# Inverse norms of queries and keys as one power on GpSimd, in a fused cross-attention and feed-forward kernel

## The chip, the cores and the metric

The kernel runs on one core of a Trainium2 chip. The metric is device time in microseconds (us) of one execution. The core has five engines with queues of their own, which meet through semaphores: TensorE (PE in the rows), VectorE (DVE), ScalarE (ACT), GpSimd (POOL) and SyncE (SP), which issues most transfers.

## What is computed

The model takes x, 8 sequences of 128 tokens of width 128, through four stages, each added to x: cross-attention, a mixture of 8 experts, an mLSTM stage with relative positions, and six layers of local attention with a gated feed-forward network. The change lies in the last stage, of which this is the part that matters:

```python
def l2norm(t):
    return t / jnp.maximum(jnp.linalg.norm(t, axis=-1, keepdims=True), 1e-12)
...
def attn_layer(x, Wqkv, qs, ksc, Wo):
    b, n, _ = x.shape
    qkv = x @ Wqkv
    q, k, v = jnp.split(qkv, 3, -1)
    sh = lambda t: t.reshape(b, n, HEADS, DIM_HEAD).transpose(0, 2, 1, 3)
    q, k, v = (sh(q), sh(k), sh(v))
    q = l2norm(q) * qs
    k = l2norm(k) * ksc
    ...
    q = q * cos * scale + rotate_half(q) * sin * scale
    inv = 1.0 / scale
    k = k * cos * inv + rotate_half(k) * sin * inv
    out = local_attention(q, k, v)
```

`local_attention` multiplies the scores by QK_SCALE = 8, masks them to a band of 32 tokens and takes a softmax. There are 16 heads of 64.

## The kernel before

The kernel is written by hand, engine by engine: each engine's queue is the order of the Python code of its block, and every dependence is a semaphore. The first three stages are not touched but for three constants. The last stage runs for each of six layers over two groups of four sequences. A pass of `half_layer` (12 in all, of which 10 stand in a loop) handles the attention of four sequences, batches j = 0 to 3, and beside it the feed-forward part of the group before. The number u counts sequences over all passes; work for u + 1 and u + 2 is done ahead.

For one sequence n the way of queries and keys is as follows. TensorE projects them into four PSUM banks (`project_qk`; two banks of queries, two of keys). ScalarE squares each bank (`squares`, line 637). VectorE multiplies each bank with the rotary tables (`rotary`, lines 1027 and 1030), sums the squares per head into `d_ss`, 128 tokens x 32 numbers, 16 of queries and 16 of keys (`square_sums`, line 1037), and bounds them below (`floor`, line 1042). ScalarE takes a logarithm (line 657, into `d_n1`) and an exponential of minus one half of it (line 659), a first guess of the inverse norm in `d_rn`. VectorE refines it by three instructions (lines 1048, 1050 and 1052; the rows call `d_n1` and `d_n2` alike d_n) and makes `d_rq`, the queries' part times QK_SCALE (line 1057). GpSimd adds the two halves of the rotation (`rotate`, line 439) and multiplies the keys by their inverse norms, two instructions for two banks (`scale_keys`, line 448). TensorE transposes queries and keys (`transposed`, at helper line 1225; tiles 0 and 2 are queries, 1 and 3 keys, and the keys wait for semaphore `rot_k`), engines copy them out, and `scores` multiplies them. The queries are not scaled in place: VectorE takes the maximum of the scores (line 1062), multiplies it by `d_rq` (line 1065, `nb`), and ScalarE's exponential (line 666) uses `d_rq` as scale and `nb` as bias. GpSimd then multiplies the probabilities by the inverse of their sums (`scale_probs`, line 433; the inverses `rsum` come from VectorE's line 1085), and TensorE transposes them (`probs_transposed`, also line 1225).

Where the norms of u + 1 stand in each queue: in batches 0, 1 and 3 ScalarE makes its two passes behind the exponentials of banks 0 and 1 of u, VectorE refines behind the inverse sums of banks 0 and 1, and GpSimd scales the keys behind `scale_probs` of banks 0 and 1. In batch 2 ScalarE makes them ahead of all exponentials, VectorE refines behind two maxima and a gate of the feed-forward part (`ffn_gate`, line 1114), and GpSimd scales the keys ahead of `scale_probs`. `d_rn` and `d_rq` have two buffers each, `d_ss` has one.

Of the kernel before, what the change touches and what calls it, by code (L numbers as in the profile page):

```python
# [49 lines left out]
LN_SHIFT = 20  # L50
# [5 lines left out]
def rotary_constants():  # L56
# [30 lines left out]
def program(nc, x_t, ctx_t, ctx, idx_t, wa, cols, rows, consts, e_w1, e_w2, e_b2, wr, gate_w, rpe,  # L87
            w_qkv, w_o, w_1, w_2, out):
    stack = ExitStack()
    with stack:  # L90
        def sb(name, shape, dt=F32):
            return stack.enter_context(nc.sbuf_tensor(name, shape, dt))
# [20 lines left out]
        eps_col, one_col, shift_col = fix[:, 0:1], fix[:, 1:2], fix[:, 2:3]  # L113
# [259 lines left out]
        def _(pool):  # L373
# [117 lines left out]
        def _(act):  # L491
# [23 lines left out]
            act.wait_ge(sem("fix_ready"), 4)  # L515
# [163 lines left out]
            norms(0, 0)  # L679
# [5 lines left out]
            def half_layer(hl, first=False, last=False):  # L685
                for j in range(G):
# [14 lines left out]
                    if j == 2:  # L701
                        norms(u + 1, 1 - par)
# [5 lines left out]
                    if more and j != 2:  # L708
                        norms(u + 1, 1 - par)
# [36 lines left out]
        def _(dve):  # L746
# [30 lines left out]
            dve.memset(shift_col, 0.5 * LN_SHIFT * math.log(2.0)).then_inc(sem("fix_ready"), 1)  # L777
# [256 lines left out]
            def square_sums(n, cs):  # L1034
                for c in cs:
# [8 lines left out]
            def norms(n, par):  # L1044

                dve.wait_ge(sem("rn_guess"), n + 1)
                rn = d_rn[par][:, :]
                dve.scalar_tensor_tensor(d_n2[:, :], rn, -0.5, rn, ALU.mult, ALU.mult).then_inc(sem("rn_step"), 1)
                dve.wait_ge(sem("rn_step"), 2 * n + 1)
                dve.tensor_tensor(d_n2[:, :], d_n2[:, :], d_ss[:, :], ALU.mult).then_inc(sem("rn_step"), 1)  # L1050
                dve.wait_ge(sem("rn_step"), 2 * n + 2)
                dve.scalar_tensor_tensor(rn, d_n2[:, :], 1.5, rn, ALU.add, ALU.mult).then_inc(sem("rn"), 1)  # L1052
                dve.wait_ge(sem("rn"), n + 1)
                if not (isinstance(n, int) and n < 2):

                    dve.wait_ge(sem("p"), 4 * (n - 1))
                dve.tensor_scalar(d_rq[par][:, :], d_rn[par][:, 0:DH], QK_SCALE, None, ALU.mult).then_inc(sem("rq"), 1)

            def maxima(u, par, *cs):
                for c in cs:  # L1060
# [3 lines left out]
                    dve.wait_ge(sem("rq"), u + 1)  # L1064
                    dve.scalar_tensor_tensor(nb[:, c, :], mx[:, c, :], -1.0, heads(d_rq[par][:, :])[:, c // 2, :, c % 2],  # L1065
# [62 lines left out]
            norms(0, 0)  # L1128
# [4 lines left out]
            def half_layer(hl, first=False, last=False):  # L1133
                g = (hl - 1) % NG
                for j in range(G):
                    u, par = G * hl + j, j % 2
                    more = not (last and j == G - 1)
                    if j == 2:
# [8 lines left out]
                        norms(u + 1, 1 - par)  # L1147
# [3 lines left out]
                    else:  # L1151
# [10 lines left out]
                        if more:  # L1162
                            norms(u + 1, 1 - par)
# [56 lines left out]
        def _(pe):  # L1220
# [21 lines left out]
            pe.wait_ge(sem("fix_ready"), 4)  # L1242
# [532 lines left out]
```

## Time and profile before

| | us |
|---|---|
| median of 3 runs | 1455.23 |
| lowest and highest run | 1449.88, 1459.55 |
| span of the profiled execution | 1452.6 |

The profile is of one execution; its span runs from its first to its last instruction, and the page gives no other time for that execution. Times in rows are us from the start of the span unless marked ns. A row of a timeline gives the start, the time until the last of its instructions ended, the engine, the line, the operation with its tile and its sources, the count, and in brackets how long the engine was idle before and who ended that. `ar`, `con` and `fix` are the large areas of SBUF that most tiles are cut from, `bank` is PSUM.

### The profile page before, as it was taken

Reading aid. Unit: us, or ns where it says so; the run is one execution under the profiler, and the core shown is the slowest. Engines: PE = TensorE matmul, PEld = TensorE weight load, DVE = VectorE, ACT = ScalarE, POOL = GpSimd, SP = SyncE. Lnnn points to the kernel's source line nnn. Section 1 sums busy time; section 2 is a strip of 40 time slices with the busy share of each in tenths; the row PEclk is TensorE's granted clock in tenths of the full one; section 3 lists DMA queues with packets and bytes.
Section 4 is the critical chain, followed back from the end, with each engine's and each line's share of the span. In section 5 each row is a group of like instructions: output and inputs, shape, how many; then the busy total and the mean of one; then the engine's idle time right before and its main releaser. Section 6 shows DMA issues by size and latency. Waiting matters only on the chain.

```text
span 1452.6 us, 34428 instructions
## 1 busy us (share of the span) xinstructions
PE 1260.0 (87%) x12362; PEld 783.0 (54%) x12362; DVE 1058.4 (73%) x2164; ACT 881.6 (61%) x2720; POOL 717.0 (49%) x743
## 2 busy tenths in 40 slices
PE   5997999599767799888889898888988988899975
PEld 3884676457534455555555555545555555555542
DVE  5664434446868888787988878798888878798862
ACT  4662112133436777687777768677776768777771
POOL 6777700400026665556564655566555555656440
PEclk8886999899979999999999999999999999999997
DMA  4221201013300000010000200001000200000000
GB/s 143 59 55 52 74 29 58 0 65 130 124 0 2 2 2 2 3 55 21 1 3 1 74 2 1 3 7 69 1 2 2 74 3 1 3 1 30 1 2 14
DMA packets 25734, 42.62 MB, mean 29 GB/s; under 512 B 3686, under 2 KB 18028, under 8 KB 24828
## 3 DMA queue, kind: packets, MB, share of 16 engines
q1 hardware_dynamic: 21468, 32.05, 6.3%
q0 software_dynamic: 4128, 8.46, 2.2%
q8 instruction: 120, 1.97, 0.5%
q14 instruction: 18, 0.15, 0.0%
HBM read 31.58 MB, written 0.52 MB: 22 GB/s over the span
## 4 chain that ended last, share of the span: by engine, by line
PE 44%; DVE 26%; issue 11%; ACT 11%; POOL 6%; DVEq 1%; DMA 0%; POOLq 0%; SPq 0%; ACTq 0%
PE bank L1222 38%; ACT ar L666 7%; PE bank L1225 7%; DVE ar L1027 4%; DVE ar L1030 4%; DVE mx L1062 3%; POOL ar L433 2%; DVE d_ss L1037 2%; POOL ar L439 2%; DVE ar L1114 2%; POOL ar L448 2%; DVE ar L1070 1%; DVE nb L1065 1%; ACT ar L637 1%; ACT ar L493 1%
## 5 line engine op out<-in xcount | busy, mean ns | idle before, releaser
L1222 PE MATMUL bank<-ar 64*32 64x64 f32 (+7 forms) x9208 | 539.7, 257 | 36.4 <-issue 11.1
L1222 PEld LDWEIGHTS bank<-ar 64*32 64x32 f32 (+2 forms) x9208 | 365.8, 127 | 205.2 <-issue 165.8
L666 ACT ACTIVATE ar<-bank,nb,d_rq 128x128 f32<-128x128 f32 x768 | 341.8, 464 | 121.4 <-DVE nb L1065 121.2
L1225 PE MATMUL bank<-con,ar 128*128 128x128 f32 x1832 | 272.9, 293 | 94.3 <-POOL ar L433 34.1
L433 POOL TENSOR_TENSOR ar<-ar,rsum 128x512 f32<-128x512 f32 x192 | 197.3, 1039 | 308.8 <-DVE rsum L1085 308.8
L1225 PEld LDWEIGHTS bank<-con,ar 128*128 128x128 f32 x1832 | 219.7, 150 | 174.3 <-issue 60.4
L493 ACT ACTIVATE ar<-bank 128x512 f32<-128x512 f32 (+1 forms) x426 | 244.8, 607 | 98.2 <-PE bank L1222 57.2
L1222 PE MATMUL bank<-ar,d_xs 128*128 (+1 forms) x576 | 271.2, 608 | 4.3 <-issue 4.2
L439 POOL TENSOR_TENSOR ar<-ar 128x512 f32<-128x512 f32 x192 | 238.5, 1276 | 26.0 <-DVE ar L1030 25.9
L666 ACT ACTIVATION_READ_ACCUMULATOR ar<-bank,nb,d_rq 128x1 f32 x768 | 161.7, 211 | 0.0
L1222 PEld LDWEIGHTS bank<-ar,d_xs 128*128 128x128 f32 x576 | 103.3, 193 | 105.3 <-issue 104.5
L1062 DVE TENSOR_REDUCE mx<-bank 128x4 f32<-128x512 f32 x192 | 131.1, 683 | 26.1 <-PE bank L1222 26.1
L1027 DVE TENSOR_TENSOR ar<-bank,d_tab 128x512 f32<-128x512 f32 x192 | 131.1, 683 | 25.0 <-ACT ar L637 25.0
L448 POOL TENSOR_TENSOR ar<-ar,d_rn 128x512 f32<-128x512 f32 x96 | 103.7, 1102 | 81.5 <-DVE d_rn L1052 81.5
L387 POOL DMA_INDIRECT ar<-rpe,idx x128 | 122.5, 957 | 42.0 <-issue 42.0
L1030 DVE TENSOR_TENSOR ar<-bank,d_tab 128x512 f32<-128x512 f32 x192 | 130.8, 681 | 0.0
L637 ACT ACTIVATE ar<-bank 128x512 f32<-128x512 f32 x192 | 111.5, 607 | 29.3 <-PE bank L1222 24.2
L1037 DVE TENSOR_REDUCE d_ss<-ar 128x8 f32<-128x512 f32 x192 | 121.2, 674 | 0.0
L425 POOL COPY d_xs<-xn 64x128 f32 (+1 forms) x48 | 14.0, 292 | 134.8 <-DVE xn L765 123.5
L1070 DVE COPY ar<-bank 128x512 f32<-128x512 f32 x96 | 62.6, 682 | 24.1 <-PE bank L1225 22.5
L570 ACT ACTIVATE ar<-bank,b_b 128x512 f32<-128x512 f32 x32 | 22.0, 687 | 91.4 <-PE bank L1222 91.4
L1085 DVE RECIPROCAL rsum<-sums 128x4 f32<-128x4 f32 x192 | 31.4, 172 | 58.0 <-ACT ar L666 57.7
(173 smaller groups left out, 1153.2 us busy)
## 6 DMA issues: line engine op xcount, KB each, us to landing
ar<-w_qkv SPq DMA_DIRECT2D x6, 1536.0 KB, 7.3
ar<-ar SPq DMA_DIRECT2D x16, 512.0 KB, 2.9
ar<-e_w SPq DMA_DIRECT2D x16, 256.0 KB, 3.1
ar<-w_o SPq DMA_DIRECT2D x6, 512.0 KB, 3.8
ar<-rpe,idx POOLq DMA_INDIRECT x128
ar<-w SPq DMA_DIRECT2D x6, 341.0 KB
ar<-w SPq DMA_DIRECT2D x6, 128.0 KB
xt<-x_t SPq DMA_DIRECT2D x1, 512.0 KB, 3.7
```

Source lines behind the costliest of these rows:

```text
L433: pool.tensor_tensor(probs[:, c], probs[:, c], r, ALU.mult).then_inc(sem("p_scaled"), 1)
L439: pool.tensor_tensor(d_qk[:, c, :], d_t1[:, c, :], d_t2[:, c, :], ALU.add).then_inc(sem("rot_sum"), 1)
L448: pool.tensor_tensor(k, k, r, ALU.mult).then_inc(sem("rot_k"), 1)
L493: return act.activation(dst, src, ACT.Copy)
L637: act.activation(d_sq[:, c, :], f32v(c), ACT.Square).then_inc(sem("sq"), 1)
L666: e = act.activation(probs[:, c, i, :], bank[4 + c][:, i * S:(i + 1) * S], ACT.Exp, bias=nb[:, c, i:i + 1], scale=rq[:, c // 2, i, c % 2:c ...
L1027: dve.tensor_tensor(d_t1[:, c, :].rearrange("p (h d) -> p h d", d=DD), f32v(c).rearrange("p (h d) -> p h d", d=DD), table(0).unsqueeze(1). ...
L1030: dve.tensor_tensor(d_t2[:, c, :].rearrange("p (h z d) -> p h z d", z=2, d=DD // 2), src[:, :, ::-1, :], table(1).rearrange("p (z d) -> p ...
L1037: dve.reduce_sum(d_ss[:, 8 * c:8 * c + 8], d_sq[:, c, :].rearrange("p (h d) -> p h d", d=DD), AX.X) \
L1062: dve.reduce_max(mx[:, c, :], bank3(4 + c, 4), AX.X).then_inc(sem("mx"), 1)
L1222: return pe.matmul(dst, lhs_t, rhs, start=start, stop=stop, **kw)
L1225: return pe.transpose(dst, src, ident[0:src.shape[0], 0:src.shape[0]])
```

## The change

In `scale_keys` GpSimd raises `d_ss` to the power -0.5 and writes `d_rn` at once, by a product-like instruction of two inputs whose second is a tile of constants, `d_half`. ScalarE's `norms` (two instructions) and VectorE's `norms` (four) are gone with their tiles. QK_SCALE moves into the query part of the rotary tables, which the host makes, so that `d_rn` serves where `d_rq` did. The waits move: GpSimd waits for `ss_floor`, and, before it overwrites a buffer of `d_rn`, for the exponentials that read it (`p`); VectorE waits for `rn` before it writes new sums into `d_ss`; lines 1061 and 666 of before wait for or read `d_rn`.

```diff
-    for n, z in enumerate((scale, f(1.0) / scale)):
+    for n, z in enumerate((scale * f(QK_SCALE), f(1.0) / scale)):
...
+            pool.memset(d_half[:, :], -0.5).then_inc(sem("half_ready"), 1)
...
+            def norms(n, parity):
+
+                pool.wait_ge(sem("ss_floor"), n + 1)
+                if not (isinstance(n, int) and n < 2):
+
+                    pool.wait_ge(sem("p"), 4 * (n - 1))
+                pool.tensor_tensor(d_rn[parity][:, :], d_ss[:, :], d_half[:, :], ALU.pow) \
+                    .then_inc(sem("rn"), 1)
+
             def scale_keys(n, parity):
 
+                norms(n, parity)
                 pool.wait_ge(sem("rn"), n + 1)
...
-            def norms(n, par):
-
-                act.wait_ge(sem("ss_floor"), n + 1)
-                act.activation(d_n1[:, :], d_ss[:, :], ACT.Ln, scale=2.0 ** LN_SHIFT).then_inc(sem("ss_log"), 1)
-                act.wait_ge(sem("ss_log"), n + 1)
-                act.activation(d_rn[par][:, :], d_n1[:, :], ACT.Exp, bias=shift_col, scale=-0.5).then_inc(sem("rn_guess"), 1)
...
-                rq = heads(d_rq[par][:, :])
+                rq = heads(d_rn[par][:, 0:DH])
...
             def square_sums(n, cs):
+                if not (isinstance(n, int) and n == 0) and cs[0] == 0:
+
+                    dve.wait_ge(sem("rn"), n)
...
-            def norms(n, par):
-
-                dve.wait_ge(sem("rn_guess"), n + 1)
-                rn = d_rn[par][:, :]
-                dve.scalar_tensor_tensor(d_n2[:, :], rn, -0.5, rn, ALU.mult, ALU.mult).then_inc(sem("rn_step"), 1)
-                dve.wait_ge(sem("rn_step"), 2 * n + 1)
-                dve.tensor_tensor(d_n2[:, :], d_n2[:, :], d_ss[:, :], ALU.mult).then_inc(sem("rn_step"), 1)
-                dve.wait_ge(sem("rn_step"), 2 * n + 2)
-                dve.scalar_tensor_tensor(rn, d_n2[:, :], 1.5, rn, ALU.add, ALU.mult).then_inc(sem("rn"), 1)
-                dve.wait_ge(sem("rn"), n + 1)
-                if not (isinstance(n, int) and n < 2):
-
-                    dve.wait_ge(sem("p"), 4 * (n - 1))
-                dve.tensor_scalar(d_rq[par][:, :], d_rn[par][:, 0:DH], QK_SCALE, None, ALU.mult).then_inc(sem("rq"), 1)
...
-                    dve.wait_ge(sem("rq"), u + 1)
-                    dve.scalar_tensor_tensor(nb[:, c, :], mx[:, c, :], -1.0, heads(d_rq[par][:, :])[:, c // 2, :, c % 2],
+                    dve.wait_ge(sem("rn"), u + 1)
+                    dve.scalar_tensor_tensor(nb[:, c, :], mx[:, c, :], -1.0, heads(d_rn[par][:, 0:DH])[:, c // 2, :, c % 2],
```

On GpSimd, in batch 2 of the loop's pass, the keys stand ahead of the probabilities (lines 439, 448 and 433 of before are 437, 456 and 431 in the changed file, and 445 is the power). Before:

```order
L439 TENSOR_TENSOR ar<-ar 128x512
L443 REGISTER_ALU
L448 TENSOR_TENSOR ar<-ar,d_rn 128x512 x2
L433 TENSOR_TENSOR ar<-ar,rsum 128x512 x2
L422 REGISTER_ALU
```

Now:

```order
L437 TENSOR_TENSOR ar<-ar 128x512
L441 REGISTER_ALU
L445 TENSOR_TENSOR d_rn<-d_ss,d_half 128x32
L456 TENSOR_TENSOR ar<-ar,d_rn 128x512 x2
L431 TENSOR_TENSOR ar<-ar,rsum 128x512 x2
```

The power has come in between the rotation and the key products. In batch 3 the probabilities of banks 0 and 1 come first; in batches 0 and 1 the order is the same. Before:

```order
L433 TENSOR_TENSOR ar<-ar,rsum 128x512 x2
L448 TENSOR_TENSOR ar<-ar,d_rn 128x512 x2
L422 REGISTER_ALU
L425 ISA
L425 COPY d_xs<-xn 64x128
```

Now:

```order
L431 TENSOR_TENSOR ar<-ar,rsum 128x512 x2
L445 TENSOR_TENSOR d_rn<-d_ss,d_half 128x32
L456 TENSOR_TENSOR ar<-ar,d_rn 128x512 x2
L420 REGISTER_ALU
L423 ISA
L423 COPY d_xs<-xn 64x128
```

Here the power stands behind the probabilities and ahead of the keys. On VectorE, in batch 1, the four instructions stood between the inverse sums of bank 1 and the maximum of bank 2. Before:

```order
L1042 TENSOR_SCALAR d_ss<-d_ss 128x32
L1085 RECIPROCAL rsum<-sums 128x4
L1046 REGISTER_ALU
L1048 SCALAR_TENSOR_TENSOR d_n<-d_rn 128x32
L1049 ISA
L1050 TENSOR_TENSOR d_n<-d_n,d_ss 128x32
L1051 REGISTER_ALU
L1052 SCALAR_TENSOR_TENSOR d_rn<-d_n,d_rn 128x32
L1057 TENSOR_SCALAR d_rq<-d_rn 128x16
L1062 TENSOR_REDUCE mx<-bank 128x4
L1065 SCALAR_TENSOR_TENSOR nb<-mx,d_rq 128x4
```

Now:

```order
L1041 TENSOR_SCALAR d_ss<-d_ss 128x32
L1069 RECIPROCAL rsum<-sums 128x4
L1046 TENSOR_REDUCE mx<-bank 128x4
L1049 SCALAR_TENSOR_TENSOR nb<-mx,d_rn 128x4
L752 SCALAR_TENSOR_TENSOR ln_t<-ln_y 128x512
```

The maximum follows the inverse sums directly.

## Rows read from the trace of the kernel before

**Rows 1.** The page: busy us, share of the span, count of instructions by engine.

```profile
PE 1260.0 (87%) x12362; PEld 783.0 (54%) x12362; DVE 1058.4 (73%) x2164; ACT 881.6 (61%) x2720; POOL 717.0 (49%) x743
```

**Rows 2.** The page: the chain that ended last, share by engine.

```profile
PE 44%; DVE 26%; issue 11%; ACT 11%; POOL 6%; DVEq 1%; DMA 0%; POOLq 0%; SPq 0%; ACTq 0%
```

**Rows 3.** Tile d_rn: ns min/median/max; then who waited for it, us, times.

```profile
L659 ACT ACTIVATE d_rn<-d_n,fix x48: 321/321/323, 426.8 to 1388.8; 128x32 f32<-128x32 f32 x48
L1048 DVE SCALAR_TENSOR_TENSOR d_n<-d_rn x48: 184/872/876, 427.2 to 1390.6; 128x32 f32<-128x32 f32 x48
L1052 DVE SCALAR_TENSOR_TENSOR d_rn<-d_n,d_rn x48: 191/191/193, 427.6 to 1391.0; 128x32 f32<-128x32 f32 x48
...
  POOL ar L448: 81.5, 48
  PE bank L1225: 27.1, 32
```

**Rows 4.** Timeline of PE, 757 to 842 us: transposes of probabilities and keys.

```profile
771.97 1.91 PE L1225 MATMUL bank<-con,ar 128*128 128x128 f32 x16
...
791.36 1.07 PE L1225 MATMUL bank<-con,ar 128*128 128x128 f32 x8 [1.05 <-POOL ar L448]
792.88 0.63 PE L1225 MATMUL bank<-con,ar 128*128 128x128 f32 x4 [0.46 <-POOL ar L448]
...
812.90 0.66 PE L1225 MATMUL bank<-con,ar 128*128 128x128 f32 x4 [0.45 <-POOL ar L433]
813.90 1.97 PE L1225 MATMUL bank<-con,ar 128*128 128x128 f32 x16 [0.34 <-POOL ar L433]
...
832.32 1.66 PE L1225 MATMUL bank<-con,ar 128*128 128x128 f32 x12 [0.96 <-POOL ar L448]
```

**Rows 5.** Timeline of POOL, 757 to 842 us.

```profile
765.93 1.04 POOL L433 TENSOR_TENSOR ar<-ar,rsum 128x512 f32<-128x512 f32 x1 [1.17 <-DVE rsum L1085]
...
788.55 1.04 POOL L433 TENSOR_TENSOR ar<-ar,rsum 128x512 f32<-128x512 f32 x1 [1.21 <-DVE rsum L1085]
790.17 2.56 POOL L448 TENSOR_TENSOR ar<-ar,d_rn 128x512 f32<-128x512 f32 x2 [0.58 <-DVE d_rn L1052]
...
809.80 2.04 POOL L448 TENSOR_TENSOR ar<-ar,d_rn 128x512 f32<-128x512 f32 x2 [4.73 <-DVE d_rn L1052]
811.80 2.04 POOL L433 TENSOR_TENSOR ar<-ar,rsum 128x512 f32<-128x512 f32 x2
...
814.59 0.29 POOL L427 COPY d_xs<-xn 64x127 f32 x1 [0.17 <-POOL d_xs L425]
...
829.60 1.04 POOL L433 TENSOR_TENSOR ar<-ar,rsum 128x512 f32<-128x512 f32 x1 [0.72 <-DVE rsum L1085]
831.22 2.04 POOL L448 TENSOR_TENSOR ar<-ar,d_rn 128x512 f32<-128x512 f32 x2 [0.58 <-DVE d_rn L1052]
```

**Rows 6.** POOL's groups by form: busy us, mean ns of one, idle before.

```profile
L439 POOL TENSOR_TENSOR ar<-ar 128x512 f32<-128x512 f32 x192 | 238.5, 1276 | 26.0 <-DVE ar L1030 25.9
L433 POOL TENSOR_TENSOR ar<-ar,rsum 128x512 f32<-128x512 f32 x192 | 197.3, 1039 | 308.8 <-DVE rsum L1085 308.8
...
L393 POOL TENSOR_TENSOR d_tab<-con,row 128x128 f32<-128x128 f32 x6 | 2.7, 449 | 0.1
...
L403 POOL TENSOR_TENSOR c_z<-c_gw 128x8 f32<-128x8 f32 x2 | 0.4, 194 | 0.0
```

**Rows 7.** Timeline of DVE, 757 to 842 us.

```profile
788.77 0.87 DVE L1048 SCALAR_TENSOR_TENSOR d_n<-d_rn 128x32 f32<-128x32 f32 x1 [0.29 <-ACT d_rn L659]
...
806.58 0.18 DVE L1042 TENSOR_SCALAR d_ss<-d_ss 128x32 f32<-128x32 f32 x1
...
807.39 0.16 DVE L1065 SCALAR_TENSOR_TENSOR nb<-mx,d_rq 128x4 f32<-128x4 f32 x1
...
811.25 0.18 DVE L1085 RECIPROCAL rsum<-sums 128x4 f32<-128x4 f32 x1 [0.64 <-ACT ar L666]
...
813.19 0.67 DVE L1065 SCALAR_TENSOR_TENSOR nb<-mx,d_rq 128x4 f32<-128x4 f32 x1
```

More of the change, by code:

```diff
@@ L49 @@
 NORM_FLOOR = 1e-24
-LN_SHIFT = 20
 HIDDEN_BANKS = ((5, 4), (0, 1), (2, 3))
@@ L112, in program @@
         fix = sb("fix", [P, 4])
-        eps_col, one_col, shift_col = fix[:, 0:1], fix[:, 1:2], fix[:, 2:3]
+        eps_col, one_col = fix[:, 0:1], fix[:, 1:2]
         ident16 = sb("ident16", [P, P], BF16)
@@ L252, in program @@
         d_rn = [sb(f"d_rn{n}", [P, 2 * DH]) for n in range(2)]
-        d_n1 = sb("d_n1", [P, 2 * DH])
-        d_n2 = sb("d_n2", [P, 2 * DH])
-        d_rq = [sb(f"d_rq{n}", [P, DH]) for n in range(2)]
+        d_half = sb("d_half", [P, 2 * DH])
         bank = [stack.enter_context(nc.psum_tensor(f"bank{n}", [P, N], F32)) for n in range(8)]
@@ L448, in scale_keys @@
                     pool.tensor_tensor(k, k, r, ALU.mult).then_inc(sem("rot_k"), 1)
+            pool.wait_ge(sem("half_ready"), 1)
             pool.wait_ge(sem("xn"), LN_D + 1)
@@ L514, in _ @@
             act.preload_act_table_set(TABLES)
-            act.wait_ge(sem("fix_ready"), 4)
+            act.wait_ge(sem("fix_ready"), 3)
             act.wait_ge(sem("consts_loaded"), 48)
@@ L678, in _ @@
             squares(0, range(4))
-            norms(0, 0)
             qkt_out(0, (0,))
@@ L700, in half_layer @@
                         act.preload_act_table_set(TABLES)
-                    if j == 2:
-                        norms(u + 1, 1 - par)
                     exps(u, par, 0)
@@ L707, in half_layer @@
                     exps(u, par, 1)
-                    if more and j != 2:
-                        norms(u + 1, 1 - par)
                     if j == 1 and not first:
@@ L776, in _ @@
             dve.memset(one_col, 1.0).then_inc(sem("fix_ready"), 1)
-            dve.memset(shift_col, 0.5 * LN_SHIFT * math.log(2.0)).then_inc(sem("fix_ready"), 1)
             for n in range(2):
@@ L1127, in _ @@
             floor(0)
-            norms(0, 0)
             for t in (2, 3):
@@ L1146, in half_layer @@
                         maxima(u, par, 1)
-                        norms(u + 1, 1 - par)
                         ot_out(u - 1, j - 1)
@@ L1161, in half_layer @@
                         sums_out(u, 1)
-                        if more:
-                            norms(u + 1, 1 - par)
                     if j == 2 and not first:
@@ L1241, in _ @@
             pe.wait_ge(sem("x_loaded"), 16)
-            pe.wait_ge(sem("fix_ready"), 4)
+            pe.wait_ge(sem("fix_ready"), 3)
             stage_ln(LN_A)
```

## The prediction

> **What bounds the kernel now.** I read the page's busy shares first. No engine is full: TensorE (PE) is busy 87% of the 1452.6 us, VectorE (DVE) 73%, ScalarE (ACT) 61%, GpSimd (POOL) 49% [rows 1]. The chain that ended last changes engine all the time, PE 44%, DVE 26%, ACT 11%, POOL 6% [rows 2]. So a change is worth what it does to the hand-overs between engines, not the busy time that it takes away. The attention and feed-forward stage is 12 passes of `half_layer` with four batches (j = 0 to 3) each; its 48 exponentials of the norms start from 426.8 to 1388.8 us [rows 3], 962 / 47 x 4 = 81.9 us a pass.
>
> The view of the tile `d_rn`, the inverse norms, says who depends on them [rows 3]. POOL stood idle 81.5 us for them, once in each of the 48 batches, before it multiplies the keys (line 448). PE in turn waited 27.1 us in 32 places for that product, before it transposes keys. So the norms lie on the path, but in some batches only. The timelines of one pass (757 to 842 us) say which: PE's queue shows in j = 1 waits of 1.05 and 0.46 us for line 448, in j = 3 one of 0.96 us, in j = 2 waits of 0.45 and 0.34 us for line 433 (which in this batch stands behind the keys), and none in j = 0, where 16 transposes follow without a gap at 771.97 [rows 4].
>
> **What goes, what comes.** In each batch two ACT passes (0.32 us for the exponential) and four small DVE instructions go; the first of these takes 0.87 us in the median, though 0.18 at its fastest [rows 3]. One POOL instruction comes, a power on 128x32 numbers; call its time p. It stands right ahead of the two key products, and POOL must see it finished before them: as between line 425 and line 427, 0.17 us [rows 5]. What p is decides the result, and the trace of before has no power in it.
>
> **Price of p.** POOL's two-input products take 0.194 us for 8 columns, 0.449 for 128 and 1.039 for 512 [rows 6]. From 128 to 512 that is (1.039 - 0.449) / 384 = 1.54 ns a column, 0.049 us for 32 columns; 0.194 less 8 columns leaves 0.18 us that each instruction pays. The lower end is a power as cheap as one product: 0.18 + 0.05 = 0.23 us. It can't be less, since it reads the same two inputs. For the upper end there is no row. A power needs a logarithm and an exponential, worked out in arithmetic; if each step costs as much as one pass over 32 columns, 27 steps are 0.18 + 27 x 0.049 = 1.5 us, 100 steps 5.1 us. I take 1.5, an estimate; the number of steps is my choice, at the lower part of the range because the nearest rows are the cheap products. Both ends are kept.
>
> **j = 0: nothing.** POOL is free of its probabilities at 765.93 + 1.04 = 766.97 [rows 5]. PE comes to the keys behind eight of its 16 transposes, at about 771.97 + 0.95 = 772.9 [rows 4]. With p, the 0.17 and one product of 1.04, the first keys are ready at 768.2 + p. PE's queue hides a power of up to 4.7 us; beyond that the rest shows.
>
> **j = 1: p - 0.93.** The sums of squares are ready by 788.77, when DVE's refining starts [rows 7], but POOL is at line 433 until 788.55 + 1.04 = 789.59 [rows 5], and in the new order the power stands behind that. The products end at 789.59 + p + 0.17 + 2.04 = 791.80 + p, today at 790.17 + 2.56 = 792.73 [rows 5]. PE waits for them.
>
> **j = 3: p - 0.41.** POOL is free at 829.60 + 1.04 = 830.64; the products end at 832.85 + p, today at 831.22 + 2.04 = 833.26 [rows 5]. PE waits here too [rows 4]. So in both batches the change removes a wait of about 0.58 us [rows 5] and puts p + 0.17 in its place.
>
> **j = 2: p - 1.40.** Here POOL is idle 4.73 us until the norms come at 809.80 [rows 5], because DVE has other work between the floor (806.58 + 0.18 = 806.76) and its refining [rows 7]. The power can run from 806.8, key products end about 809.0 + p, and line 433 no longer queues behind them: its second product starts when the sums are there (811.25 + 0.18 [rows 7]), is done at 812.5, and PE's 0.45 and 0.34 us go, 0.79 in all. Against this stands a cost. DVE's instruction with two SBUF inputs waits while POOL works: the one at 788.77 takes 0.87 us instead of 0.18 and ends at 789.64, just after POOL's product at 789.59; that at 813.19 takes 0.67 and ends at 813.86, as POOL's pair from 811.80 does at 813.84 [rows 5, 7]. The maxima's product (line 1065) is ready at 807.39 [rows 7], in the middle of the power: it is held until 806.8 + p, which is p - 0.6 for a p over 0.6, and everything behind it in DVE's queue with it, the last feed-forward gate first, for which PE waits. Together p - 0.6 - 0.79.
>
> The Trainium skill says the same of the hold (SBUF — State Buffer, "Who interferes with whom"): a VectorE instruction with two SBUF inputs and a GpSimd instruction that reads SBUF exclude each other, whichever starts first, for the whole instruction. The trace agrees, 0.87 against 0.18 us. By it the long power also holds VectorE, and the sum is the one below; without it j = 2 would be -0.79 and the sum at p = 1.5 would be 12 x (0.57 + 1.09 - 0.79) = +10 us.
>
> **Sum.** (p - 0.93) + (p - 0.41) + (p - 1.40) = 3p - 2.74 us a pass, times 12 passes. At p = 1.5: 1.76 x 12 = +21 us. The profiled span becomes 1452.6 + 21.1 = 1473.7; the span is 2.6 us under the median of the runs, 1455.23, which is kept: 1476.3 us. What I cost at nothing: ACT's 0.32 and its logarithm (ACT waits for DVE's line 1065 right after), the new wait of DVE for `rn` ahead of its next sums (the power is over long before: the keys of j = 1 are done at 792.73), the preset of `d_half` (once, at the start), and DVE's four instructions, since what DVE does next needs PE's key transposes. If that last cover is gone the result is the low end below.
>
> **Rivals.**
> - *The power is cheap* (p about 0.3). For it: POOL's time goes with what it reads, 1.04 us for a product of 512 columns but 1.28 us for a sum of two full streams [rows 6], so arithmetic may hide behind the reads. Against it: no row shows more than one operation. Then j = 1 gives -0.63, j = 3 -0.11, j = 2 -0.79: 12 x -1.53 = -18 us, 1437. It decides below p = 0.46, where the sum, with j = 2 at -0.79, is 2p - 2.13 = -1.21 a pass (1%). If DVE's earlier start in j = 1 and j = 3 also carried through (it could go on at 788.77, where its refining begins [rows 7], and not as POOL's products start, at 790.17 [rows 5]), 12 x 2 x 1.4 = 34 us would be the most, 1421. A rule of the Trainium skill would lead there (GPSIMD Engine Reference, "Performance versus the Vector engine"): from three operations an element on, a body issues about three a cycle, at 1.2 GHz; 27 operations on 32 columns would by that page be an estimate of 0.24 us beside the fixed part. No trace here shows it.
> - *One wait for another* (p about 0.9): 3p - 2.74 is zero, 1455. The removed wait and the power are equal. For it: the waits of 0.58 us [rows 5] that go are short, so a power of moderate cost uses up all that they give. Against it: it needs p to fall into a narrow stretch.
> - *A chain of dependent steps* (p about 2.8: 27 steps at twice a pass): 12 x (8.4 - 2.74) = +68 us, 1523. For it: a step that needs the one before it can't overlap it, and a polynomial is made of such steps. Against it: the cheapest rows, 0.19 us for a whole product [rows 6], are far from it. The Trainium skill has a rule for it (GPSIMD Engine Reference, "Performance pitfalls for Q7 kernels"): dependent fp32 steps cost 4 cycles each; 27 of them on 32 columns are by that page an estimate of 2.9 us. No trace here shows it either. Its tail is open: past p = 4.7 j = 0 pays as well, so p = 5 is over +147 us, about 1600.
>
> **How the numbers follow.** A measurement of this kernel can tell about 1%, 14.6 us. The forecast is p between 1.3 and 2.5, +14 to +57 us, 1469 to 1512 for this case alone: chance 0.30, point 1476. The chain of steps, p over 2.5: 0.20. Equal waits, p from 0.46 to 1.3: 0.25. The cheap power: 0.25. So slower 0.50, within 1% 0.25, faster 0.25. The range reaches from 1430 (the cheap power with a part of DVE's earlier start) to 1595 (p near 4.8), which leaves out 1 in 20 below and about 1 in 8 above.
>
> **What would show it.** The duration of the power in the changed trace, first of all, against 1.5 us. Then: POOL's idle time ahead of line 448's successor, 81.5 us before, down to the 0.17 us gaps; PE's waits for the key products longer by p - 0.9 in j = 1 and p - 0.4 in j = 3, none in j = 0; the 0.45 and 0.34 us in j = 2 gone; DVE's maxima product in j = 2 held until the power ends. I am wrong if the power takes under 1 us, or if passes change by something other than 3p - 2.74.

## The result and the profile after

The changed kernel takes 1655.89 us (median of 4 runs, 1653.69 to 1656.93), the kernel before 1454.71 us in 4 runs beside it (1449.88 to 1459.55): a ratio of 1.137, with a 95% interval of 1.134 to 1.140. It is slower by 201 us, and its time lies well above the 1595 us at which the predicted range ended. The profiled execution took 1654.88 us, its span 1653.1.

The page of the changed kernel gives this to set beside [rows 1, 2]: busy us by engine with instruction counts, and the share of each engine in the chain that ended last, then the chain by line.

```profile
PE 1308.5 (79%) x12362; PEld 830.7 (50%) x12362; DVE 1003.5 (61%) x1971; ACT 859.5 (52%) x2624; POOL 977.1 (59%) x792
...
POOL 35%; PE 31%; issue 18%; DVE 11%; ACT 3%; POOLq 1%; DMA 0%; DVEq 0%; SPq 0%; ACTq 0%
...
PE bank L1202 21%; POOL d_rn L445 16%; PE bank L1205 9%; POOL ar L437 9%; POOL ar L431 6%; POOL ar L456 4%; DVE ar L1026 2%; DVE ar L1023 2%; ACT ar L668 1%; DVE mx L1046 1%; DVE d_ss L1036 1%; ACT ar L646 1%; DVE ln_y L760 1%; DVE ar L786 1%; DVE ar L1059 1%
```

VectorE and ScalarE have less to do, as the change says: 193 and 96 instructions fewer, 54.9 and 22.1 us of busy time. GpSimd has 49 more and 260.1 us more, and its share of the chain goes from 6% to 35%, 16% of it in the power at line 445 alone. PE has the same 12,362 matmuls as before, but they take 48.5 us longer.

The view of the tile `d_rn` answers to [rows 3] (ns shortest, median, longest; first and last start in us; then what its engine waited for ahead of it and who waited for it, in us and times).

```profile
L1049 DVE SCALAR_TENSOR_TENSOR nb<-mx,d_rn x192: 161/163/874, 439.2 to 1609.5; 128x4 f32<-128x4 f32 x192
L445 POOL TENSOR_TENSOR d_rn<-d_ss,d_half x48: 5436/5437/5976, 421.8 to 1583.8; 128x32 f32<-128x32 f32 x48
...
  DVE d_ss L1041: 30.1, 13
...
  PE bank L1205: 165.1, 36
...
  POOL ar L456: 1.8, 10
```

The power takes 5.44 us, 3.6 times the 1.5 us of the forecast and a little above the 5.1 us that stood as its upper bound. GpSimd's idle time ahead of the key products is gone as forecast (81.5 us before, 1.8 now); against that it now stands idle 30.1 us in 13 places for the sums of squares, ahead of the power. PE's waits for the key products have grown from 27.1 to 165.1 us. Between the first and the last of the 48 powers lie 1162 us, 98.9 us a pass where there were 81.9 [rows 3]: 17.0 x 12 = 204 us. The stage of the passes holds the whole loss.

The timelines of one pass show it in order (start, duration, engine, line, count, then in brackets the idle time before it and what ended it). First PE, for [rows 4]: batches 3, 0, 1 and 2 of the pass.

```profile
923.30 2.82 PE L1205 MATMUL bank<-con,ar 128*128 128x128 f32 x12 [5.86 <-POOL ar L456]
926.05 1.98 PE L1202 MATMUL bank<-ar 128*64 128x128 f32 x16
...
948.40 1.09 PE L1205 MATMUL bank<-con,ar 128*128 128x128 f32 x8 [0.99 <-POOL ar L456]
...
972.40 2.79 PE L1205 MATMUL bank<-con,ar 128*128 128x128 f32 x12 [6.49 <-POOL ar L456]
...
997.06 3.88 PE L1205 MATMUL bank<-con,ar 128*128 128x128 f32 x20 [2.89 <-POOL ar L431]
```

Then GpSimd, for [rows 5], in the same stretch.

```profile
915.69 1.04 POOL L431 TENSOR_TENSOR ar<-ar,rsum 128x512 f32<-128x512 f32 x1 [0.72 <-DVE rsum L1069]
916.69 5.44 POOL L445 TENSOR_TENSOR d_rn<-d_ss,d_half 128x32 f32<-128x32 f32 x1
922.20 2.04 POOL L456 TENSOR_TENSOR ar<-ar,d_rn 128x512 f32<-128x512 f32 x2
...
965.16 5.97 POOL L445 TENSOR_TENSOR d_rn<-d_ss,d_half 128x32 f32<-128x32 f32 x1
...
988.45 5.44 POOL L445 TENSOR_TENSOR d_rn<-d_ss,d_half 128x32 f32<-128x32 f32 x1 [2.52 <-DVE d_ss L1041]
993.97 2.04 POOL L456 TENSOR_TENSOR ar<-ar,d_rn 128x512 f32<-128x512 f32 x2
995.97 2.04 POOL L431 TENSOR_TENSOR ar<-ar,rsum 128x512 f32<-128x512 f32 x2
```

And VectorE, for [rows 7].

```profile
918.80 0.16 DVE L1049 SCALAR_TENSOR_TENSOR nb<-mx,d_rn 128x4 f32<-128x4 f32 x1
...
965.15 0.69 DVE L752 SCALAR_TENSOR_TENSOR ln_t<-ln_y 128x512 f32<-128x512 f32 x1
...
989.00 0.16 DVE L1049 SCALAR_TENSOR_TENSOR nb<-mx,d_rn 128x4 f32<-128x4 f32 x1
```

Three things are to be read here. In batches 1 and 3 PE stands still for longer than a whole power: 6.49 us beside the 5.97 of batch 1, 5.86 beside the 5.44 of batch 3. In batch 2 it waits 2.89 us, not for the keys but for the probabilities of line 431, which in this batch stand behind the power and both key products on GpSimd. And the waits leave a second trace: the 12 key transposes of batch 3 take 2.82 us, where the same 12 took 1.66 [rows 4]. The view by windows says why (us, length, then busy us and count of PE, PEld, DVE, ACT, POOL, then the granted TensorE clock as a part of 2.4 GHz, DMA share, GB/s). First the changed kernel, the wait in batch 3 and the 29 matmuls behind it:

```profile
917.44:923.30 5.86, 0.00 (x1) 0.01 (x1) 1.45 (x3) 1.22 (x6) 5.78 (x3) 0.55 0.00 0
923.30:928.03 4.73, 4.73 (x29) 4.07 (x29) 1.55 (x4) 2.36 (x9) 2.47 (x4) 0.50 0.01 3
```

Then the same 29 matmuls in the kernel before:

```profile
832.32:835.00 2.68, 2.68 (x29) 2.20 (x29) 2.65 (x6) 2.68 (x12) 1.51 (x3) 1.00 0.02 6
```

After PE has done nothing for 5.86 us, the granted clock is 0.50, the lower level of 1.2 GHz, and 29 matmuls take 4.73 us in place of 2.68 at 2.4 GHz. Behind this wait the same work costs 2.05 us more. That is one pass and not the mean: in the kernel before, 3 of the 11 such stretches start slowly as well (12 transposes in 2.80 to 2.82 us). Experiment 7 prices the clock over the whole run.

### The profile page after: what moved, and what is told of

Its sections match the earlier page's. It is cut to its first block, busy times and chain, and to the rows that moved or that the text cites. A ratio compares the mean times of both kernels' runs of the same rounds, so it can differ in the third digit from the quotient of the medians.

```text
span 1653.1 us, 34086 instructions
## 1 busy us (share of the span) xinstructions
PE 1308.5 (79%) x12362; PEld 830.7 (50%) x12362; DVE 1003.5 (61%) x1971; ACT 859.5 (52%) x2624; POOL 977.1 (59%) x792
## 3 DMA queue, kind: packets, MB, share of 16 engines
q8 instruction: 121, 1.98, 0.5%
## 4 chain that ended last, share of the span: by engine, by line
POOL 35%; PE 31%; issue 18%; DVE 11%; ACT 3%; POOLq 1%; DMA 0%; DVEq 0%; SPq 0%; ACTq 0%
PE bank L1202 21%; POOL d_rn L445 16%; PE bank L1205 9%; POOL ar L437 9%; POOL ar L431 6%; POOL ar L456 4%; DVE ar L1026 2%; DVE ar L1023 2%; ACT ar L668 1%; DVE mx L1046 1%; DVE d_ss L1036 1%; ACT ar L646 1%; DVE ln_y L760 1%; DVE ar L786 1%; DVE ar L1059 1%
## 5 line engine op out<-in xcount | busy, mean ns | idle before, releaser
L1202 PE MATMUL bank<-ar 64*32 64x64 f32 (+7 forms) x9208 | 552.5, 261 | 27.1 <-DVE ar L1098 10.2
L1205 PE MATMUL bank<-con,ar 128*128 128x128 f32 x1832 | 309.1, 321 | 256.6 <-POOL ar L456 165.1
L1202 PEld LDWEIGHTS bank<-ar 64*32 64x32 f32 (+2 forms) x9208 | 377.3, 129 | 196.6 <-issue 163.8
L1205 PEld LDWEIGHTS bank<-con,ar 128*128 128x128 f32 x1832 | 254.2, 166 | 333.9 <-issue 151.4
L668 ACT ACTIVATE ar<-bank,nb,d_rn 128x128 f32<-128x128 f32 x768 | 341.4, 462 | 112.2 <-DVE nb L1049 111.1
L502 ACT ACTIVATE ar<-bank 128x512 f32<-128x512 f32 (+1 forms) x426 | 239.8, 597 | 304.1 <-PE bank L1205 231.9
L445 POOL TENSOR_TENSOR d_rn<-d_ss,d_half 128x32 f32<-128x32 f32 x48 | 266.9, 5561 | 30.1 <-DVE d_ss L1041 30.1
L1059 DVE COPY ar<-bank 128x512 f32<-128x512 f32 x96 | 65.4, 690 | 179.9 <-PE bank L1205 179.5
L1023 DVE TENSOR_TENSOR ar<-bank,d_tab 128x512 f32<-128x512 f32 x192 | 131.2, 683 | 61.4 <-ACT ar L646 61.4
L668 ACT ACTIVATION_READ_ACCUMULATOR ar<-bank,nb,d_rn 128x1 f32 x768 | 159.7, 208 | 0.0
L1054 DVE COPY ar<-bank 128x512 f32<-128x512 f32 x96 | 63.9, 685 | 69.0 <-PE bank L1205 67.3
L456 POOL TENSOR_TENSOR ar<-ar,d_rn 128x512 f32<-128x512 f32 x96 | 98.0, 1042 | 4.7 <-POOL d_rn L445 1.8
```

Source lines behind the costliest of these rows:

```text
L445: pool.tensor_tensor(d_rn[parity][:, :], d_ss[:, :], d_half[:, :], ALU.pow) \
L456: pool.tensor_tensor(k, k, r, ALU.mult).then_inc(sem("rot_k"), 1)
L502: return act.activation(dst, src, ACT.Copy)
L668: e = act.activation(probs[:, c, i, :], bank[4 + c][:, i * S:(i + 1) * S], ACT.Exp, bias=nb[:, c, i:i + 1], scale=rq[:, c // 2, i, c % 2:c ...
L1023: dve.tensor_tensor(d_t1[:, c, :].rearrange("p (h d) -> p h d", d=DD), f32v(c).rearrange("p (h d) -> p h d", d=DD), table(0).unsqueeze(1). ...
L1202: return pe.matmul(dst, lhs_t, rhs, start=start, stop=stop, **kw)
```

## The experiments

The leading theory after the result was: the power is the whole loss, by its duration on the path in batches 1, 2 and 3 of each pass, with the lower clock behind the waits on top. The rivals: another part of the change (the norms' new place in GpSimd's queue, VectorE's new wait for `rn`, the lost steps) costs by itself; or the loss is the same in every batch; or VectorE is held by the power. Times are medians; the ratio is to the kernel before on the same chip, with a 95% interval. The experiments ran on several chips, on which the kernel before took 1450.93 to 1453.69 us (1454.71 beside the changed kernel); where runs of two of them are compared closely, each is taken by its distance from the kernel before beside it.

**1. All of the change but the power.** The power becomes a product with 0.1; the inverse norms are then not norms. Order, waits and shapes stay.

```diff
-pool.memset(d_half[:, :], -0.5)
+pool.memset(d_half[:, :], 0.1)
-pool.tensor_tensor(d_rn[parity][:, :], d_ss[:, :], d_half[:, :], ALU.pow)
+pool.tensor_tensor(d_rn[parity][:, :], d_ss[:, :], d_half[:, :], ALU.mult)
```

> The changed kernel with a product (times 0.1) where the power stands, so that the norms aren't norms: everything of the change but the power's own time. Theory (the power's 5.44 us are what costs): one product of 128x32 takes about 0.23 us, and the run is faster than the kernel before by the cheap rival's sum, 12 x 1.67 = 20 us, to 1435, at most 1421 if VectorE's earlier start carries through. Rival (the new place in GpSimd's queue, or the moved waits, cost something themselves): 1455 or more.

Measured: 1443.44 us, 0.993 (0.990 to 0.996), 10 us faster than before, though 8 us above the 1435 that was expected of the run. So the rest of the change costs nothing on balance: neither the norms' new place in GpSimd's queue nor VectorE's wait for `rn` shows a cost. The tile `d_rn` of this run:

```profile
L445 POOL TENSOR_TENSOR d_rn<-d_ss,d_half x48: 250/252/792, 422.4 to 1377.5; 128x32 f32<-128x32 f32 x48
...
  PE bank L1205: 22.6, 23
```

The same instruction, on the same 128x32 numbers, takes 0.252 us as a product and 5.437 us as a power. This run is also the cheap rival of the prediction made real (p = 0.25), and it gains half of that rival's sum, which at this p is 12 x (-0.68 - 0.16 - 0.79) = -19.6 us. Where the other half stays, its timeline of PE shows in batches 1 and 3 (starts at 789.33 and 828.90):

```profile
789.33 1.63 PE L1205 MATMUL bank<-con,ar 128*128 128x128 f32 x12 [1.30 <-POOL ar L456]
...
828.90 2.53 PE L1205 MATMUL bank<-con,ar 128*128 128x128 f32 x12 [0.67 <-POOL ar L456]
```

PE still waits 1.30 and 0.67 us for the key products, where it waited 1.05 and 0.46, and 0.96 [rows 4]. That is 0.21 and 0.29 us less, where the sum had 0.68 and 0.16: batch 1 gives only a third of its term. GpSimd's timeline says why:

```profile
787.27 0.79 POOL L445 TENSOR_TENSOR d_rn<-d_ss,d_half 128x32 f32<-128x32 f32 x1
```

In batch 1, and there alone, the product takes 0.79 us: VectorE's instruction of 512 columns with two inputs from SBUF (line 752) starts beside it, at 787.26. In the kernel before, the same instruction (line 755 there) ran beside the key products, and their pair took 2.56 us in place of 2.04 [rows 5]. The prediction's -0.93 counts these 0.52 us as won; they only move to the instruction ahead of the keys. With 0.79 us in batch 1 the sum is 12 x (-0.14 - 0.16 - 0.79) = -13 us, near the 10 measured. And in batch 3 the 12 transposes take 2.53 us, not 1.66 [rows 4]; the window over them and what follows has a granted clock of 0.55 in this pass:

```profile
828.90:832.55 3.65, 3.65 (x24) 3.32 (x26) 2.48 (x7) 2.89 (x13) 1.68 (x4) 0.55 0.02 4
```

How the last 3 us split between waits and clock was not measured.

**2. A quarter of the power.** Only 8 of the 32 columns go through it; the other norms are a constant.

```diff
-pool.tensor_tensor(d_rn[parity][:, :], d_ss[:, :], d_half[:, :], ALU.pow)
+pool.tensor_tensor(d_rn[parity][:, 0:8], d_ss[:, 0:8], d_half[:, 0:8], ALU.pow)
```

> The changed kernel with the power on 8 of the 32 columns alone; the other 24 norms stay at a constant. Theory (the price goes by the column, (5.44 - 0.18) / 32 = 0.164 us each): the power takes 0.18 + 8 x 0.164 = 1.5 us, and the run lies between 1445 and 1480. Rival (most of the 5.44 us is paid once for each instruction): over 4 us, and 1590 or more.

```profile
L446 POOL TENSOR_TENSOR d_rn<-d_ss,d_half x48: 1646/1647/2187, 425.3 to 1426.1; 128x8 f32<-128x8 f32 x48
```

Measured: 1485.8 us, 1.021 (1.016 to 1.027). The power takes 1.647 us. That is near the 1.5 us of the forecast, so this run tests its sum without its price: at 1.647 the sum is 12 x (3 x 1.647 - 2.74) = +26 us, and the run is 32 us slower than before (by the interval, 23 to 39). That the two agree is in part luck, as rows of PE and VectorE in batches 1 and 2 show:

```profile
809.45 2.79 PE L1206 MATMUL bank<-con,ar 128*128 128x128 f32 x12 [2.70 <-POOL ar L457]
```

```profile
825.79 0.17 DVE L1050 SCALAR_TENSOR_TENSOR nb<-mx,d_rn 128x4 f32<-128x4 f32 x1
```

```profile
830.89 2.40 PE L1206 MATMUL bank<-con,ar 128*128 128x128 f32 x20
```

In batch 2 VectorE's maxima product runs at its usual length inside the power (825.24 to 826.89), and PE's 20 transposes wait for nothing: the batch gains its 0.79 us, and the hold that the sum charges there isn't seen. Without it the sum would be 12 x (0.72 + 1.24 - 0.79) = +14 us. In its place stands a cost that the sum leaves out: in batch 1 the 12 transposes behind the wait take 2.79 us, not 1.07 + 0.63 [rows 4], and PE's matmuls are busy 1282.9 us in this run, 22.9 more than before. The time lies above the 1445 to 1480 us that was expected of the run, by 6 us. From 8 to 32 columns a power grows by (5.437 - 1.647) / 24 = 0.158 us a column; 0.38 us are left that don't depend on the columns.

**3 to 6. One batch at a time.** The power runs in one batch of each pass, in the others the product of the first experiment stands in its place. The four kernels differ in one condition (here for batch 0; the others have 3, 1 and 2):

```diff
-pool.tensor_tensor(d_rn[parity][:, :], d_ss[:, :], d_half[:, :], ALU.pow)
+pool.tensor_tensor(d_rn[parity][:, :], d_ss[:, :], d_half[:, :] if power else d_tenth[:, :],
+                   ALU.pow if power else ALU.mult)
...
-scale_keys(u + 1, (j + 1) % 2)
+scale_keys(u + 1, (j + 1) % 2, j == 0)
```

Batch 0:

> The power in batch 0 of each pass alone, a product (times 0.1) in the other three; three quarters of the norms aren't norms. Theory (PE's queue hides 4.7 us of it there): 12 x 0.74 = 9 us over the run with products everywhere, up to 20 with a slower PE after the wait. Rival (a power costs its 5.2 us more wherever it stands, as GpSimd is in the chain throughout): 62 us over that run.

Batch 3 (11 powers, since the last pass prepares no further batch):

> The power in batch 3 of each pass alone, a product (times 0.1) in the other three; three quarters of the norms aren't norms. Theory (nothing hides it there, and TensorE's granted clock falls in the wait of 5.9 us, so that its next transposes and products take about 2 us more): 12 x (5.2 + 2) = 86 us over the run with products everywhere. Rival (the wait alone, the clock changes nothing on the path): 62 us. Rival (VectorE is held by the power): more than 86.

Batch 1:

> The power in batch 1 of each pass alone, a product (times 0.1) in the other three; three quarters of the norms aren't norms. Theory (as in batch 3, 5.2 us of wait and a slower TensorE behind it): 12 x (5.2 + 1.4) = 79 us over the run with products everywhere, 1522. Rival (VectorE is the late one in batch 1 and hides about 1 us): 62 to 67 us over it, 1505 to 1510.

Batch 2:

> The power in batch 2 of each pass alone, a product (times 0.1) in the other three; three quarters of the norms aren't norms. Theory (batches pay apart, and what the others leave of the changed kernel's 212 us over the run with products is this one's): 212 - 18 - 72 - 78 = 44 us over it, 1487, the smallest of the three that pay, since GpSimd is idle there before the norms are needed; and VectorE's maxima product is not held (0.16 us), as in the changed trace. Rival (the power holds VectorE, as the prediction had it): that product takes some 5 us in batch 2, and the run is 62 us or more over it, 1505.

Measured, and set against the first experiment's 1443.44 us (the formula is the prediction's, at p = 5.437, against its own value at p = 0.252):

| power in | us | ratio to before | over product, us | one power, us | by the formula |
|---|---|---|---|---|---|
| batch 0 | 1460.98 | 1.004 (1.001 to 1.007) | 17.5 | 1.46 | 0.74 |
| batch 1 | 1521.24 | 1.048 (1.045 to 1.051) | 77.8 | 6.48 | 5.19 |
| batch 2 | 1487.40 | 1.025 (1.022 to 1.029) | 44.0 | 3.67 | 4.83 |
| batch 3 | 1515.64 | 1.043 (1.037 to 1.048) | 72.2 | 6.56 | 5.19 |

The four together are 211.5 us; the changed kernel is 1655.89 - 1443.44 = 212.5 us over the product. Batches 1 and 2 ran on chips where the kernel before is 2.6 and 2.8 us faster than beside the product; set against that they are 80.4 and 46.7 us, and the sum is 216.8 against 211.4. The batches add up to within some 5 us, so each can be explained alone, and the rival of an equal loss in each batch is out. Batch 3's 72.2 us lie between the 62 of a wait alone and the 86 that was expected of it. The rows of PE say what each is. Batch 0 first, in the kernel that has the power there:

```profile
781.74 1.09 PE L1207 MATMUL bank<-con,ar 128*128 128x128 f32 x8 [0.99 <-POOL ar L458]
```

A wait of 0.99 us where there was none: PE's queue of other transposes hides 4.4 of the 5.4 us. Over the run PE waits 38.5 us for keys, 15.9 more than the 22.6 with products everywhere: 5.17 us in the first pass and 0.63 to 2.01 in each of the others. Batch 3, in its own kernel:

```profile
772.02 2.82 PE L1207 MATMUL bank<-con,ar 128*128 128x128 f32 x12 [5.86 <-POOL ar L458]
```

The wait and the slow matmuls behind it are those of the changed kernel, with only this batch's power in it. The wait is 5.86 - 0.67 = 5.19 us more than with the product, all of the difference between 5.437 and 0.252; the other 1.4 us of the 6.56 must lie elsewhere, and most of it can be seen in the matmuls behind the wait: the 12 take 2.82 us against 2.53 with the product, the next 16 take 1.98 against 1.71, the next 7 take 3.66 against 3.27, 0.95 us in all. Batch 1, in its own kernel, and the powers there:

```profile
823.77 2.79 PE L1207 MATMUL bank<-con,ar 128*128 128x128 f32 x12 [6.48 <-POOL ar L458]
```

```profile
L447 POOL TENSOR_TENSOR d_rn<-d_ss,d_half x12: 5464/5974/5977, 465.2 to 1435.6; 128x32 f32<-128x32 f32 x12
```

Here the power takes 5.97 us in the median: VectorE's instruction at line 752, which has two inputs from SBUF, runs beside it from the start (965.15 to 965.84 in the changed kernel, the power from 965.16), and the power is 0.54 us longer than alone. PE's wait is 6.48 - 1.30 = 5.18 us more than with the product, which takes 0.79 us there: again the whole difference.

Batch 2, in its own kernel; GpSimd, VectorE and PE, each from its timeline:

```profile
818.92 5.44 POOL L447 TENSOR_TENSOR d_rn<-d_ss,d_half 128x32 f32<-128x32 f32 x1 [2.50 <-DVE d_ss L1043]
```

```profile
819.47 0.16 DVE L1051 SCALAR_TENSOR_TENSOR nb<-mx,d_rn 128x4 f32<-128x4 f32 x1
```

```profile
827.54 0.76 PE L1207 MATMUL bank<-con,ar 128*128 128x128 f32 x4 [2.90 <-POOL ar L433]
828.54 3.33 PE L1207 MATMUL bank<-con,ar 128*128 128x128 f32 x16 [0.24 <-POOL ar L433]
```

VectorE's maxima product starts 0.55 us into the power, takes its usual 0.16 us and is done 4.7 us before the power is. The hold that the prediction charged to this batch isn't there. PE waits for the probabilities instead, 2.90 + 0.24 us where it was 0.45 + 0.34 [rows 4], and the 20 matmuls then take 4.09 us. With the product in this place they need no wait and 2.40 us, so that 3.14 + 1.69 = 4.83 us can be seen here; 3.67 arrive in the time. Over the whole run PE's waits for probabilities are 32.9 us longer than with the product (61.4 against 28.5), while those for the rotation (line 439) and for the feed-forward gate (line 1100) are 3.4 and 4.8 us shorter; where the rest of the other 1.2 us comes back wasn't followed.

**7. The waits filled.** The changed kernel as it is, with 18 more matmuls on PE (bf16, 128x128 by 512 columns, into the bank that the transposes fill next, so that nothing reads them) ahead of the wait for the keys in batches 1 and 3. PE then works through most of the wait. If the clock behind the waits costs nothing, this can't help.

```diff
 def transposed(n, ts, values=True, fill=0):
...
+    if t == 1:
+        for _ in range(fill):
+            mm(f32v(t), ident16[:, :], band16[:, :].unsqueeze(1).broadcast_to([P, 4, S]))
...
-transposed(u + 1, (1, 2), early)
+transposed(u + 1, (1, 2), early, 18 if j in (1, 3) else 0)
```

> The changed kernel, and in batches 1 and 3 TensorE does 18 products that nobody reads (bf16, 128x512) in the bank that it will fill anyway, ahead of its wait for the keys; they take some 4.9 us of the wait of 5.9 to 6.5 us. Nothing waits longer for it. Theory (the fall of the granted clock in the wait makes the work behind it slower, 1.2 to 2 us each time): 23 waits, 28 to 46 us less than the changed kernel, 1610 to 1628. Rival (the slower transposes are hidden, or the clock falls all the same): 1650 to 1660.

Measured: 1622.74 us (1620.44 to 1625.21), 1.118 (1.115 to 1.121): more work on PE makes the changed kernel faster, by 33 us between the medians and by 30 in the distance from the kernel before beside each (201.2 and 171.7 us). The timeline of PE in it, batches 3 and 1:

```profile
912.18 1.66 PE L1205 MATMUL bank<-con,ar 128*128 128x128 f32 x12 [1.97 <-POOL ar L456]
913.76 1.09 PE L1202 MATMUL bank<-ar 128*64 128x128 f32 x16
...
959.00 2.82 PE L1205 MATMUL bank<-con,ar 128*128 128x128 f32 x12 [2.51 <-POOL ar L456]
961.75 1.16 PE L1202 MATMUL bank<-ar 128*64 128x128 f32 x16
```

In batch 3 the transposes are back at 1.66 and 1.09 us; in batch 1, behind the 2.51 us of waiting that are left, the first 12 still take 2.82 in this pass and only the next 16 are fast; in six of the 12 passes the first 12 take 1.72. The windows over the whole stage of passes, columns as above, for the changed kernel, this one and the kernel before:

```profile
425.00:1600.00 1175.00, 916.82 (x10186) 562.06 (x10186) 765.31 (x1531) 699.20 (x2131) 812.76 (x612) 0.88 0.03 11
```

```profile
425.00:1560.00 1135.00, 969.91 (x10560) 563.14 (x10558) 762.36 (x1522) 694.77 (x2114) 809.99 (x607) 0.96 0.04 12
```

```profile
430.00:1400.00 970.00, 862.94 (x10179) 508.83 (x10177) 814.60 (x1719) 714.94 (x2224) 552.55 (x562) 0.98 0.04 14
```

The granted clock goes from 0.88 to 0.96, near the 0.98 of the kernel before. So some 30 of the 201 us, at least, are the clock: 29.5 / 23 = 1.3 us for each of the 23 waits of batches 1 and 3, near the 1.4 that were left over in batch 3 above.

**8. Queries' norms behind the keys.** The power is cut in two: the keys' 16 columns ahead of the key products, the queries' 16 behind them, ahead of the probabilities of banks 2 and 3; VectorE waits for the second half before it uses the norms. The result is the same function.

```diff
-pool.tensor_tensor(d_rn[parity][:, :], d_ss[:, :], d_half[:, :], ALU.pow)
+pool.tensor_tensor(d_rn[parity][:, DH:], d_ss[:, DH:], d_half[:, DH:], ALU.pow)
...
+def query_norms(n, parity):
+    pool.tensor_tensor(d_rn[parity][:, 0:DH], d_ss[:, 0:DH], d_half[:, 0:DH], ALU.pow).then_inc(sem("rn_q"), 1)
...
+query_norms(u + 1, (j + 1) % 2)
```

> The power in two halves: 16 columns of the keys ahead of the key products, 16 of the queries behind them, ahead of the probabilities of banks 2 and 3. The measured price (0.38 us and 0.158 us a column) makes each half 2.9 us. Theory (only what stands ahead of the keys costs): 2.66 us more than a product in 35 batches 1, 2 and 3, 93 us, and up to 25 us for TensorE's clock, over the product's 1443: 1536 to 1561. Rival (GpSimd's queue is full, the second half costs as well, ahead of the probabilities): over 1600, near the changed kernel's 1656.

```profile
L445 POOL TENSOR_TENSOR d_rn<-d_ss,d_half x48: 2908/2910/3449, 420.2 to 1456.8; 128x16 f32<-128x16 f32 x48
...
L449 POOL TENSOR_TENSOR d_rn<-d_ss,d_half x48: 2897/2899/2958, 425.2 to 1463.7; 128x16 f32<-128x16 f32 x48
...
  PE bank L1212: 85.4, 24
```

Measured: 1527.01 us, 1.055 (1.051 to 1.059), 9 us under the stretch that was expected. GpSimd does more work than in the changed kernel (2.91 + 2.90 us in two instructions), and the kernel is some 125 us faster: PE waits 85.4 us for keys, not 165.1. What counts is the power ahead of the keys, not the power as a whole. The 2.91 us lie on the line through 8 and 32 columns: 0.38 + 16 x 0.158 = 2.91.

**9. Norms on ScalarE alone.** The logarithm and the exponential go back to ScalarE at their old places; the power and the refining steps of VectorE are both left out, so that the norms are as exact as ScalarE's two functions are.

```diff
-pool.tensor_tensor(d_rn[parity][:, :], d_ss[:, :], d_half[:, :], ALU.pow)
...
+act.activation(d_n1[:, :], d_ss[:, :], ACT.Ln, scale=2.0 ** LN_SHIFT).then_inc(sem("ss_log"), 1)
+act.wait_ge(sem("ss_log"), n + 1)
+act.activation(d_rn[par][:, :], d_n1[:, :], ACT.Exp, bias=shift_col, scale=-0.5).then_inc(sem("rn"), 1)
```

> No power: ScalarE's logarithm and exponential of before, at their old place, write the norms at once, without the three refining steps and the fourth instruction on VectorE; the rest as in the changed kernel. The norms are as exact as ScalarE's tables. Theory (the norms' end decides in batches 1, 2 and 3): keys can start as soon as GpSimd is free in batches 1 and 3 (0.58 us earlier) and before the probabilities in batch 2 (0.79 us), 12 x 1.95 = 23 us less than before, about 1431. Rival (as with the product, half of what is freed is lost to the next wait): 10 us less, 1443.

Measured: 1426.34 us (1419.62 to 1430.86), 0.983 (0.980 to 0.986): faster than the kernel before by 25 us and than the changed one by some 226. The tile `d_rn` of this run:

```profile
L446 POOL TENSOR_TENSOR ar<-ar,d_rn x96: 1039/1042/1492, 423.4 to 1362.2; 128x512 f32<-128x512 f32 x96
L659 ACT ACTIVATE d_rn<-d_n,fix x48: 321/322/322, 423.0 to 1360.8; 128x32 f32<-128x32 f32 x48
...
  POOL ar L446: 32.0, 13
  PE bank L1209: 13.3, 34
```

GpSimd waits 32.0 us for norms where it was 81.5, PE 13.3 us where it was 27.1 [rows 3]. Here the four VectorE instructions go and nothing takes their place on the way to the keys.

## Why the prediction missed

The forecast was 1476.3 us with a range of 1430 to 1595; measured were 1655.89. The direction was right, the size was not, and the steps fared as follows.

**The price of the power: the step that failed.** The prediction took 1.5 us, "27 steps" of one pass over 32 columns each at the rate of a product. Measured are 5.437 us. A power column costs 0.158 us where a product's column costs 1.54 ns [rows 6], about 100 times as much. The upper bound, 100 such steps or 5.1 us, happens to be near it; what was wrong was to choose the low part of the range "because the nearest rows are the cheap products". Those rows showed what one operation on a column costs and nothing about how many of them a power is. With 5.437 in place of 1.5 the same formula, 3p - 2.74 and 0.74 for batch 0, gives 14.3 x 12 = +172 us, and +178 with the 5.97 us that the power takes in batch 1; the price alone explains most of the miss. The two rules of the Trainium skill that the prediction set beside its rivals (GPSIMD Engine Reference, "Performance versus the Vector engine" and "Performance pitfalls for Q7 kernels") led there to estimates of 0.24 and 2.9 us for 27 operations; the measured 5.437 us is above both, so 27 was too few operations, or each takes longer. Which of the two, the runs don't show.

**The structure of the sum: right where PE waits for keys.** Batches 1 and 3 pay the whole power. Against the product, batch 3's wait grew by 5.19 us, exactly p's difference, and batch 1's by 5.18. Batch 1's -0.93 was misread all the same: 0.52 us of it are VectorE's line 755, which held the key products before and holds the power now (0.54 us). Batch 0 was hidden up to about 4.7 us as said; at 5.437 it pays (0.74 by the formula; PE's wait is 15.9 / 12 = 1.33 in the mean, the time 1.46). Near the forecast's own price the quarter power gave +32 us (23 to 39) where the formula has +26, in part by luck: a hold that isn't there and a clock that was left out nearly balance.

**The clock: a term that was missing.** PE's waits were counted at their length. Behind them the granted clock is 0.50 and the next 29 matmuls take 4.73 us, not 2.68, in the pass shown. Filling the waits gives some 30 us back, so the term is at least that. With the formula's +172 it makes +202 against +201 measured; so close a sum is luck in part, since the formula is 0.54 us a pass short in batch 1 and reaches batch 2's cost by a cause that isn't there.

**The hold of VectorE in batch 2: wrong.** The prediction held the maxima product until the power ended, p - 0.6. It ran inside the power, in 0.16 us. By the rule of the Trainium skill quoted there (SBUF — State Buffer, "Who interferes with whom") the two exclude each other for the whole instruction; the trace agrees for GpSimd's products, 0.87 against 0.18 us [rows 3, 7], and contradicts it for the power, 0.16 us inside 5.44. In the changed trace every maxima product that starts inside a power, 0.54 to 5.2 us after its start, takes 0.16 to 0.17 us. The measurement decides. The prediction's sum without the hold, a flat -0.79, was wrong as well: batch 2 pays 3.67 us a pass, because line 431's probabilities stand behind the power and the key products. The prediction had the key products end at 809.0 + p and the sums ready at 811.25 + 0.18 = 811.43, but went on as if the first always came first; that holds up to p = 2.4, and at 5.44 the probabilities are 3.0 us late, near the 2.89 that PE waits. So the charge of p - 1.40 = 4.04 us came out near the truth for a reason that doesn't exist.

**What was costed at nothing: borne out as a whole.** With the product in its place the rest of the change is 10 us faster than before: ScalarE's and VectorE's lost instructions, the new wait for `rn` and the norms' new place in GpSimd's queue add no cost that shows.

**The rivals.** The cheap power, 12 x -1.53 = -18 us, gave -10 when it was made real: in batch 1 PE's wait for the keys shrank by 0.21 us, not 0.68, as VectorE's line 752 makes the instruction ahead of the keys 0.54 us longer there. The chain of dependent steps had the right side and too small a price (2.8 us, 1523), and its open tail, "p = 5 is over +147 us, about 1600", is what happened, at a p still larger and with the clock on top.

## What to carry to other kernels

An operation that no row shows has to be priced from what it does, and where the bounds lie a factor of 20 apart the choice of a point is the whole forecast; one small run of that operation alone is worth more than any working. An instruction put on the path of an engine that feeds TensorE was paid twice here where it opened a long gap: once as the wait, once in the slower matmuls behind it. And before a chain of instructions is replaced, it is worth trying to leave steps out: here the chain without its refining is the fastest version, 1426.34 us, with norms only as exact as ScalarE's functions.

## What the hardware showed that was not expected

- A power on GpSimd takes 0.38 us and 0.158 us for each column of 128 numbers: 1.647 us for 8, 2.910 for 16, 5.437 for 32. A product in its place takes 0.252 us for 32.
- VectorE's two-input instructions on 4 columns take their usual 0.16 us inside a power, 0.54 us after its start or later, while beside GpSimd's products the same instruction took 0.67 us [rows 7]. The other way round, one of 512 columns that started with the power (965.15 and 965.16 us) made it 0.54 us longer (5.97 us).
- 18 matmuls whose result nothing reads, put into each of 23 waits of PE, made the kernel some 30 us faster.
